# Four rows per partition for the halves that stay local, and other PSUM banks for their transposes, in a four-layer graph network

## The chip, the cores and the metric

One Trainium2 chip, one NeuronCore. The metric is the device time of one execution in microseconds, lower is better. The kernel before takes 4006.18 us, the median of 3 runs (3997.16 to 4008.76).

## What is computed

x holds 100000 rows of 128 float32 features; 25000 edges have a source src, a destination dst (sorted) and attributes. Four graph layers follow one another, each added to its input and layer-normalised:

```python
x = layernorm(x + concat([x, mean of x[src] over edges into each node]) @ W + b)      # layer 0
x = layernorm(x + LightGCN with 3 propagations, averaged with its input (x))           # layer 1
x = layernorm(x + GCN: 3 times h @ W, propagate, + b, relu; then a mix; leaky relu)    # layer 2
x = layernorm(x + equivariant message passing with an MLP of the edge lengths (x))     # layer 3
```

Only nodes with an incoming edge see the edges. For all other nodes each layer is a function of the node's own row.

## The kernel before

**Data.** Tiles have C = 500 rows on P = 125 partitions, J = 4 rows each; a pair is two tiles, the halves A and B (b = 0, 1), each with its own buffers. 25 pairs cover the 25000 edges, 100 pairs all nodes. The sums over equal destinations are scans along transposed rows: four TensorE transposes bring 500 gathered rows into one PSUM bank as 128 x 500, VectorE scans them with a mask of run ends, and four transposes bring the sums back.

**Two kinds of rows.** For each of the 25000 sources the kernel also works out what that source row would be without any incoming edge (its local row), for each layer. The tables of later layers, table[3] to table[7] in HBM, have 2 x 25000 rows: the lower half has the edge results (stored from e_out), the upper half, from row E on, the local rows. A gather by slot_or_local takes an edge result where the source has one and otherwise the local row, whose index comes from col["own"]. In rounds 1 to 3 the gathers use slot_or_zero, and sources without an edge name one row of zeros.

**Rounds.** Round 0 (about 60 to 600 us) gathers source and destination rows from x, finds the runs, and keeps the source rows in x_src. Rounds 1 to 7 gather from table[r - 1], scan and store table[r]; round 8 does the message passing of layer 3 and scatters the results. Rounds 1, 2, 4, 5 and 6 also carry a chain of three stages over 125 pairs, first the 25 pairs of source rows, which enter in round 1, then 100 pairs of nodes. Stage 1 loads x_in, from x_src or from x, transposes it (ps_xT), multiplies and normalises to x2; stage 2, one pair later, transposes x2 (ps_x2T) and goes through two layers, gcn1 (ps_h1, L863) and gcn2 (ps_h2, L874); stage 3, another pair later, is gcn3 (ps_h3), then u_rows, whose result is x_out. For source pairs the results h1, h2 and h3 are kept as local rows: local_rows(b, i) on TensorE transposes h1T or h2T back, ScalarE's local(b, i) copies it from PSUM to loc[0] or loc[1], and h3_rows copies h3 to loc[2]. The local stores are those of h3 (table[6]), x_out (table[7]), x2, loc[0], loc[1] (tables 3, 4, 5). So in round 1 each half issues seven transfers: the load of x_in, five local stores and that of e_out. In round 2 it is three: x_in, x_out and e_out.

**Order.** Each engine has an order of its own, written out by hand, and waits on semaphores. TensorE in a pair of round 1: gcn3(A), x2_to_cols(A), x_to_cols(A), edge_in(A), gcn1(A), gcn3(B), x2_to_cols(B), sage(A), x_to_cols(B), edge_out(A), local_rows(A,1), gcn2(A), gcn1(B), edge_in(B), sage(B), local_rows(A,2), local_rows(B,1), gcn2(B), edge_out(B), local_rows(B,2). ScalarE: h3(A), x2T(A), xT(A), x_out(B) of the pair before, relu h1(A), h3(B), x2T(B), z(A), xT(B), root, local(A,1), h2(A), h1(B), roots, x_out(A), local(A,2), local(B,1), z(B), h2(B), root, local(B,2). VectorE: scan(A), u_rows(A), u_rows(B), u_scale(A), z_stats(A), e_out(A), scan(B), x2(A), u_scale(B), z_stats(B), e_out(B), x2(B). SyncE issues all plain transfers (L303) in one queue: the loads of the next pair, then for A and for B: h3, x_out, x2, loc[0], loc[1], e_out. Each is cut into partitions 0 to 111 and 112 to 124, two issues. POOL issues four gathers per half (L641), when the transposes have freed g_src.

**The two layouts in HBM.** edge_rows puts row j * 125 + p of a tile at partition p, so each partition has four pieces of 512 B; node_rows puts rows 4p to 4p + 3 there, one piece of 2 KB. Before, x and out go by node_rows, all else by edge_rows.

Of the kernel before, what the change touches and what calls it, by code (L numbers as in the profile page):

```python
# [26 lines left out]
ACT = mybir.ActivationFunctionType  # L27
AX_X = mybir.AxisListType.X

N, E, D = 100000, 25000, 128  # L30
P = 125
J = 4
C = P * J
T = E // P
PAIRS = E // (2 * C)
# [15 lines left out]
SRC, NODE = "source rows", "node rows"  # L51
# [32 lines left out]
def gnn_kernel(nc, a, out):  # L84
    with ExitStack() as ctx:
# [17 lines left out]
        table = [dram(f"table{r}", (E + 1 if r < 3 else 2 * E, D)) for r in range(8)]  # L103
        edge_w = dram("edge_w", (E, D))
        x_src = dram("x_src", (E, D))
# [10 lines left out]
        def early_part(parts, n, dt=F32):  # L116
# [10 lines left out]
        col = {n: sb(f"col_{n}", [P, T]) for n in names}  # L127
# [48 lines left out]
        g_src = [t[0:P] for t in g_src_all]  # L176
        g_dst = [t[0:P] for t in g_dst_all]
        x_in = pair_of("x_in", [P, J, D])
        xT = pair_of("xT", [128, C])
# [6 lines left out]
        x2T = pair_of("x2T", [128, C])  # L186
        h1T = pair_of("h1T", [128, C])
        h2T = pair_of("h2T", [128, C])
# [8 lines left out]
        loc = [pair_of(f"loc{i}", [P, J, D]) for i in range(3)]  # L197
# [33 lines left out]
        ps = {n: ctx.enter_context(nc.psum_tensor(f"ps_{n}", [128, 512], F32))  # L231
              for n in ("xT", "z", "x2T", "h1", "h2", "h3", "e", "r")}
# [5 lines left out]
        def flat(t):  # L238
            return t[:, :, :].rearrange("p j d -> p (j d)")
# [19 lines left out]
        put_xs = pair_sem("put_xs")  # L259
        put_x = pair_sem("put_x")  # L260
        put_loc = pair_sem("put_loc")
# [14 lines left out]
        def wait(eng, name, index, sep=False):  # L276

            if isinstance(index, int) and index < 0:
                return
            (wait_own if sep else lambda e, x, v: e.wait_ge(x, v))(eng, s[name], index + 1)  # L280
# [11 lines left out]
        def cols(name, g):  # L292
            return col[name][:, bass.ds(g * J, J)]

        def edge_rows(t, g, base=0):
            return t[bass.ds(g * C + base, C), :].rearrange("(j p) d -> p j d", p=P)

        def node_rows(t, g):
            return t[bass.ds(g * C, C), :].rearrange("(p j) d -> p j d", j=J)

        def transfer(eng, dst, src, sm):
            for lo, hi in SPLIT:
                eng.dma_start(dst[lo:hi], src[lo:hi]).then_inc(sm, 16)  # L303
# [47 lines left out]
        src_bank = ("xT", "z")  # L351
        dst_bank = ("e", "r")
        find_bank = ("h1", "h2")
        FOUND = J * (P + 1)
        up_bank = ("r", "h3")
        msg_bank = ("xT", "x2T")
# [44 lines left out]
        def _(sp):  # L401
# [66 lines left out]

            def keep_source(k, b):
                wait_dma(sp, got_src[b], k + 1, 16 * J)  # L470
                transfer(sp, edge_rows(x_src, 2 * k + b), g_src[b][:, :, :], put_xs[b])

            def keep_edges(k, b):
                wait(sp, "e_rdy", 2 * k + b, sep=True)
# [22 lines left out]
            def loads(r, k, part):  # L497
                for b in range(2):
                    g = 2 * k + b
                    if part.first:  # L500

                        wait(sp, "x_T", 2 * part.K + b - 2, sep=True)
                        rows_of = edge_rows(x_src, 2 * part.K + b) if part.first == SRC else \
                            node_rows(a["x"], 2 * (part.K - PAIRS) + b)
                        transfer(sp, x_in[b][:, :, :], rows_of, got_x[b])
                    if r in selfs and part.edges:
                        if r == 3:
                            if not isinstance(k, int) or k:
                                wait(sp, "e_var", 2 * PAIRS + g - 2, sep=True)
                        elif r == 7:  # L510
                            wait(sp, "e_w", 2 * g - 3, sep=True)
                        elif r != 4 or not isinstance(k, int) or k:
                            wait(sp, "e_self_T", 2 * (r - 4) * PAIRS + g - 2, sep=True)
                        for i, t in enumerate(selfs[r]):
                            transfer(sp, self_in[i][b][:, :, :], edge_rows(table[t], g), got_self[b])

            def stores(r, k, part):
                for b in range(2):
                    g = 2 * k + b
                    if part.third == SRC:  # L520
                        t = 2 * (part.K - 2) + b
                        wait(sp, "h3_sb", t, sep=True)
                        transfer(sp, edge_rows(table[6], t, E), loc[2][b][:, :, :], put_l3[b])
                    if part.third:
                        t = 2 * (part.K - 2) + b
                        wait(sp, "x_out_rdy", t, sep=True)
                        to = edge_rows(table[7], t, E) if part.third == SRC else node_rows(out, t - 2 * PAIRS)
                        transfer(sp, to, x_out[b][:, :, :], put_x[b])
                    if part.second == SRC:
                        m = 2 * (part.K - 1) + b  # L530
                        for nm in ("x2_rdy", "loc1_sb", "loc2_sb"):
                            wait(sp, nm, m, sep=True)
                        for t, buf in ((3, x2[1 - part.parity][b]), (4, loc[0][b]), (5, loc[1][b])):
                            transfer(sp, edge_rows(table[t], m, E), buf[:, :, :], put_loc[b])
                    if part.edges:
                        wait(sp, "e_rdy", 2 * (r * PAIRS + k) + b, sep=True)
                        transfer(sp, edge_rows(table[r], g), e_out[b][:, :, :], put_e[b])
# [79 lines left out]
        def _(pool):  # L617
            for n, t in index_of.items():
                pool.memset(t[96:128, :], N if n == "out_row" else 0).then_inc(s["pads"], 1)
            for t in e_out_all:  # L620
# [3 lines left out]
            pool.iota(iota_all[:, :], pattern=[[1, P]], base=1, channel_multiplier=0,  # L624
                      allow_small_or_imprecise_dtypes=True).then_inc(s["setup_pool"], 1)

            pool.iota(col["own"][:, :], pattern=[[P, T]], base=E, channel_multiplier=1,
                      allow_small_or_imprecise_dtypes=True).then_inc(s["setup_pool"], 1)
            pool.iota(centre_i[:, :], pattern=[[0, 1]], base=0, channel_multiplier=1
                      ).then_inc(s["setup_pool"], 1)  # L630
# [81 lines left out]
        def _(pe):  # L712
# [8 lines left out]
            def to_rows(bank, src):  # L721
                for j in range(J):
                    i = nc.tensor.transpose(rows(bank)[:, j, :], src[:, j * P:(j + 1) * P], ident[:, :])  # L723
                return i
# [55 lines left out]
            def body(r, k, part):  # L780
# [48 lines left out]
                def x_to_cols(b):  # L829
                    if not part.first:  # L830
                        return
                    n = n0 + b
                    wait(pe, "x_T_sb", n - 1)
                    if r in (1, 4) and b == 0 and isinstance(k, int):
                        wait(pe, "e_rdy", 2 * K - 1)
                    wait_dma(pe, got_x[b], part.K + 1, LOAD)
                    to_cols("xT", lambda j: x_in[b][:, j, :]).then_inc(s["x_T"], 1)
# [9 lines left out]
                def x2_to_cols(b):  # L847
                    if not part.second:
                        return
                    m = m0 + b  # L850
                    wait(pe, "x2_T_sb", m - 1)
                    wait(pe, "x2_rdy", m)
                    to_cols("x2T", lambda j: x2[1 - part.parity][b][:, j, :]).then_inc(s["x2_T"], 1)

                def gcn1(b):
                    if not part.second:
                        return
                    m = m0 + b
                    wait(pe, "h1_sb", m - 1)
                    if r < 3:  # L860
                        wait(pe, "loc1_sb", m - 1 if part.second == SRC else 2 * PAIRS - 1)
                    wait(pe, "x2_T_sb", m)
                    mm(ps["h1"][:, 0:C], w_gcn[0][:, :], x2T[b][:, :], start=True, stop=True  # L863
                       ).then_inc(s["h1_ps"], 1)

                def gcn2(b):
                    if not part.second:
                        return
                    m = m0 + b
                    wait(pe, "h2_sb", m - 1)  # L870
                    if r < 3:
                        wait(pe, "loc2_sb", m - 1 if part.second == SRC else 2 * PAIRS - 1)
                    wait(pe, "h1_sb", m)
                    mm(ps["h2"][:, 0:C], w_gcn[1][:, :], h1T[b][:, :], start=True, stop=True  # L874
                       ).then_inc(s["h2_ps"], 1)
# [9 lines left out]
                def local_rows(b, i):  # L885

                    if part.second != SRC:
                        return
                    wait(pe, f"h{i}_sb", m0 + b)
                    to_rows(f"h{i}", (h1T, h2T)[i - 1][b]).then_inc(s[f"loc{i}_ps"], 1)  # L890

                A, B = 0, 1
                if not part.beside:
# [149 lines left out]
        def _(act):  # L1043
            def f(out_, in_, func, bias=0.0, scale=1.0):
                return nc.scalar.activation(out_, in_, func, bias=bias, scale=scale)  # L1045
# [46 lines left out]
            def body(r, k, part):  # L1092
# [38 lines left out]
                def local(b, i):  # L1131

                    if part.second == SRC:
                        wait(act, f"loc{i}_ps", m0 + b)
                        wait_dma(act, put_loc[b], part.K - 1, 3 * LOAD)
                        f(flat(loc[i - 1][b]), ps[f"h{i}"][0:P, :], ACT.Copy).then_inc(s[f"loc{i}_sb"], 1)

                def h3_rows(b):

# [767 lines left out]
```

## Time and profile before

| | us |
|---|---|
| median of 3 runs | 4006.18 |
| profiled execution | 4007.15 |
| its span, first to last instruction | 4005.3 |
| PE busy | 2824.9 (71%) |
| DVE busy | 3044.4 (76%) |
| ACT busy | 2083.0 (52%) |
| POOL busy | 2225.8 (56%) |
| hardware DMA queue (SyncE's), share of 16 engines | 40.4% |
| software DMA queue (POOL's gathers and scatters) | 21.1% |

PE is TensorE, DVE VectorE, ACT ScalarE, POOL GpSimd, SP SyncE; a q behind a name is the engine's sequencer. Idle time stands in brackets before an instruction, with the one that ended it. The shares are means over rounds that have different limits, so they are read by round. Line numbers are those of the kernel; L1045 is ScalarE's one helper, L718, L723 and L729 are TensorE's transposes and row products.

### The profile page before, as it was taken

What the parts mean: (1) busy time and instruction counts of PE and PEld (TensorE: products, weight loads), DVE (VectorE), ACT (ScalarE), POOL (GpSimd) and SP (SyncE); (2) the same over time, 40 slices, a digit from 0 to 9 for tenths busy, and PEclk for the clock granted to TensorE, in tenths of its full rate; (3) what the DMA queues carried; (4) which work ended last, traced back from release to release, by engine and by line L of the source; (5) the groups of instructions that cost most, each with busy time, mean ns of one, the idle gap of its engine ahead of it and who ended that gap; (6) DMA issues with size and microseconds to landing.
All of it is one profiled execution on the core that took longest, in us unless ns stands there. A gap on an engine that the chain in (4) does not pass through costs nothing.

```text
span 4005.3 us, 79256 instructions
## 1 busy us (share of the span) xinstructions
PE 2824.9 (71%) x16452; PEld 2201.1 (55%) x16452; DVE 3044.4 (76%) x10179; ACT 2083.0 (52%) x5343; POOL 2225.8 (56%) x2217
## 2 busy tenths in 40 slices
PE   3677768888888862326999899989999332366665
PEld 3666666666566642224776676767677222245454
DVE  6888784777678967775888588877888788676776
ACT  1111125777689961214787677777777555311111
POOL 4777764444355645552555355544554556477776
PEclk9887778999999985556999999999999655577777
DMA  4455447999887879995555555555555566433332
GB/s 97 137 146 138 135 120 154 228 230 238 200 157 153 153 145 166 180 172 146 166 162 169 141 159 165 161 151 146 168 161 159 138 151 158 115 100 99 98 98 78
DMA packets 839621, 604.85 MB, mean 151 GB/s; under 512 B 90945, under 2 KB 754161, under 8 KB 839456
## 3 DMA queue, kind: packets, MB, share of 16 engines
q1 hardware_dynamic: 769136, 461.46, 40.4%
q0 software_dynamic: 70400, 142.50, 21.1%
q14 instruction: 61, 0.50, 0.0%
q8 instruction: 24, 0.39, 0.0%
HBM read 348.97 MB, written 256.46 MB: 151 GB/s over the span
## 4 chain that ended last, share of the span: by engine, by line
DVE 32%; issue 18%; POOL 12%; PE 11%; ACT 9%; DMA 8%; SPq 6%; DVEq 2%; ACTq 1%; POOLq 0%
DVE run L1608 6%; SPq L303 5%; POOL g_src L641 5%; POOL out_dram L696 4%; DVE u_st L1509 4%; DVE v_sb L1652 3%; DVE v_sb L1649 3%; DMA loc<-table 3%; POOL g_dst L641 2%; PE ps_e L815 2%; DVE z_st L1509 2%; DMA table<-loc 2%; ACT e_out L1045 2%; DVE u_mv L1512 2%; ACT x_out L1045 2%
## 5 line engine op out<-in xcount | busy, mean ns | idle before, releaser
L641 POOL DMA_INDIRECT g_src<-table,index_slot_or_local x1000 | 992.4, 992 | 922.6 <-PE ps_e L718 534.3
L641 POOL DMA_INDIRECT g_src<-table,index_slot_or_zero x600 | 617.6, 1029 | 617.7 <-PE ps_e L718 226.0
L1608 DVE TENSOR_TENSOR_SCAN run<-mask,run,ps_e 128x500 f32<-128x500 f32 (+1 forms) x250 | 313.2, 1253 | 241.5 <-PE ps_e L718 213.7
L1045 ACT ACTIVATE x_out<-v_sb,u_nb,u_rs 125x128 f32<-125x128 f32 x1000 | 413.0, 502 | 0.0
L723 PE MATMUL ps_r<-ident,run 128*125 128x128 f32 x400 | 92.5, 369 | 364.2 <-DVE run L1608 364.1
L863 PE MATMUL ps_h<-x2T,w_gcn 128*128 128x500 f32 x500 | 265.6, 613 | 95.7 <-ACT x2T L1045 48.5
L723 PEld LDWEIGHTS ps_r<-ident,run 128*125 128x125 f32 x400 | 73.4, 252 | 413.0 <-DVE run L1608 401.3
L874 PE MATMUL ps_h<-h1T,w_gcn 128*128 128x500 f32 x500 | 258.7, 599 | 53.8 <-ACT h1T L1045 29.0
L729 PEld LDWEIGHTS ps_h<-w_gcn,h2T 128*125 128x125 f32 x2000 | 257.8, 190 | 68.3 <-issue 63.4
L718 PE MATMUL ps_e<-ident,g_src 125*128 125x125 f32 x1200 | 216.5, 311 | 108.9 <-DMA g_src<-table,index_slot_or_local 80.5
L729 PEld LDWEIGHTS ps_z<-w_sage_self,xT 128*125 128x125 f32 x2000 | 254.9, 191 | 37.1 <-issue 34.5
L729 PE MATMUL ps_h<-w_gcn,h2T 128*125 128x128 f32 x2000 | 266.2, 277 | 4.3 <-issue 3.6
L641 POOL DMA_INDIRECT g_src<-in_x_dram,index_src x200 | 209.7, 1049 | 103.5 <-issue 58.8
L718 PEld LDWEIGHTS ps_e<-ident,g_src 125*128 125x128 f32 x1200 | 160.8, 162 | 189.2 <-issue 84.9
L729 PE MATMUL ps_z<-w_sage_self,xT 128*125 128x128 f32 x2000 | 264.5, 276 | 0.0
L641 POOL DMA_INDIRECT g_dst<-in_x_dram,index_dst x200 | 204.9, 1025 | 61.0 <-issue 58.2
L1509 DVE BATCH_NORM_STATS2 z_st<-z_sb 125x6 f32<-125x128 f32 x1000 | 218.0, 280 | 25.2 <-ACT z_sb L1045 25.0
L696 POOL DMA_INDIRECT out_dram<-e_out,index_out_row x200 | 197.9, 990 | 68.9 <-issue 60.0
L1045 ACT ACTIVATE h2T<-ps_h,b_col 128x500 f32<-128x500 f32 x250 | 172.3, 689 | 122.4 <-PE ps_h L874 122.4
L1509 DVE BATCH_NORM_STATS2 u_st<-v_sb 125x6 f32<-125x128 f32 x1000 | 218.1, 281 | 8.5
L1045 ACT ACTIVATE e_out<-ps_e,col_dv 125x128 f32<-125x128 f32 x600 | 171.0, 368 | 60.3 <-PE ps_e L817 58.7
L815 PEld LDWEIGHTS ps_e<-w_gcn,xdT 128*125 128x125 f32 x1200 | 142.7, 187 | 93.2 <-DVE xdT L1615 92.6
(283 smaller groups left out, 7455.0 us busy)
## 6 DMA issues: line engine op xcount, KB each, us to landing
table<-e_out SPq DMA_DIRECT2D x400, 224.0 KB
g_dst<-table SPq DMA_DIRECT2D x300, 224.0 KB
x_in<-in_x_dram SPq DMA_DIRECT2D x200, 224.0 KB
out_dram<-x_out SPq DMA_DIRECT2D x200, 224.0 KB
table<-loc SPq DMA_DIRECT2D x150, 224.0 KB
loc<-table SPq DMA_DIRECT2D x150, 224.0 KB
g_src<-table,index_slot_or_local POOLq DMA_INDIRECT x1000
work<-in_dst_ext_dram SPq DMA_DIRECT2D x50, 250.5 KB
```

Source lines behind the costliest of these rows:

```text
L303: eng.dma_start(dst[lo:hi], src[lo:hi]).then_inc(sm, 16)
L641: pool.indirect_dma_start(out=dst[:, j, :], out_offset=None, in_=src, in_offset=bass.IndirectOffsetOnAxis(ap=index[:, j:j + 1], axis=0)).t ...
L696: pool.indirect_dma_start(out=out, out_offset=bass.IndirectOffsetOnAxis(ap=target[:, j:j + 1], axis=0), in_=e_out_all[b][:, j, :], in_offs ...
L718: i = nc.tensor.transpose(ps[bank][:, j * P:(j + 1) * P], src(j), ident[0:P, 0:P])
L723: i = nc.tensor.transpose(rows(bank)[:, j, :], src[:, j * P:(j + 1) * P], ident[:, :])
L729: i = mm(rows(bank)[:, j, :], lhs[:, j * P:(j + 1) * P], w, start=(j == 0 if bias is not None else True), stop=bias is None, skip_group_ch ...
L815: mm(rows(bank)[:, j, :], run_self[b][:, j * P:(j + 1) * P], w_gcn[r - 4][:, :], start=j == 0, stop=False, skip_group_check=True)
L863: mm(ps["h1"][:, 0:C], w_gcn[0][:, :], x2T[b][:, :], start=True, stop=True).then_inc(s["h1_ps"], 1)
L874: mm(ps["h2"][:, 0:C], w_gcn[1][:, :], h1T[b][:, :], start=True, stop=True).then_inc(s["h2_ps"], 1)
L1045: return nc.scalar.activation(out_, in_, func, bias=bias, scale=scale)
L1509: q.inc(v.bn_stats(sts[:, j, :], x[:, j, :]))
L1608: v.tensor_tensor_scan(run[b][:, :], mask[:, bass.ds(g * C, C)], ps[e_bank(r, b)][:, 0:C], run[1 - b][:, C - 1:C], ALU.mult, ALU.add).then ...
```

## The change

Two things are changed. The local halves of tables 3 to 7 and x_src are stored by node_rows rather than edge_rows, x_src is loaded the same way, and col["own"] gives the new places: the row of partition p and column j of tile g lies at E + 500 g + 4 p + j. The SBUF side is as before. And the transposes of local_rows go to other PSUM banks: h1 to ps_x2T, h2 to ps_xT, instead of ps_h1 and ps_h2; the waits follow the banks. The waits of gcn1 and gcn2 for the copies of local rows go, those of x2_to_cols(A) and x_to_cols(A) for the last such copy of the pair before come, and local_rows waits for whoever read its new bank last.

```diff
-        def edge_rows(t, g, base=0):
-            return t[bass.ds(g * C + base, C), :].rearrange("(j p) d -> p j d", p=P)
-
-        def node_rows(t, g):
-            return t[bass.ds(g * C, C), :].rearrange("(p j) d -> p j d", j=J)
+        def edge_rows(t, g):
+            return t[bass.ds(g * C, C), :].rearrange("(j p) d -> p j d", p=P)
+
+        def node_rows(t, g, base=0):
+            return t[bass.ds(g * C + base, C), :].rearrange("(p j) d -> p j d", j=J)
...
         find_bank = ("h1", "h2")
+        local_bank = ("x2T", "xT")
         FOUND = J * (P + 1)
...
                 wait_dma(sp, got_src[b], k + 1, 16 * J)
-                transfer(sp, edge_rows(x_src, 2 * k + b), g_src[b][:, :, :], put_xs[b])
+                transfer(sp, node_rows(x_src, 2 * k + b), g_src[b][:, :, :], put_xs[b])
...
                         wait(sp, "x_T", 2 * part.K + b - 2, sep=True)
-                        rows_of = edge_rows(x_src, 2 * part.K + b) if part.first == SRC else \
+                        rows_of = node_rows(x_src, 2 * part.K + b) if part.first == SRC else \
                             node_rows(a["x"], 2 * (part.K - PAIRS) + b)
...
                         wait(sp, "h3_sb", t, sep=True)
-                        transfer(sp, edge_rows(table[6], t, E), loc[2][b][:, :, :], put_l3[b])
+                        transfer(sp, node_rows(table[6], t, E), loc[2][b][:, :, :], put_l3[b])
                     if part.third:
...
                         wait(sp, "x_out_rdy", t, sep=True)
-                        to = edge_rows(table[7], t, E) if part.third == SRC else node_rows(out, t - 2 * PAIRS)
+                        to = node_rows(table[7], t, E) if part.third == SRC else node_rows(out, t - 2 * PAIRS)
                         transfer(sp, to, x_out[b][:, :, :], put_x[b])
...
                         for t, buf in ((3, x2[1 - part.parity][b]), (4, loc[0][b]), (5, loc[1][b])):
-                            transfer(sp, edge_rows(table[t], m, E), buf[:, :, :], put_loc[b])
+                            transfer(sp, node_rows(table[t], m, E), buf[:, :, :], put_loc[b])
                     if part.edges:
...
-            pool.iota(col["own"][:, :], pattern=[[P, T]], base=E, channel_multiplier=1,
+            pool.iota(col["own"][:, :].rearrange("p (g j) -> p g j", j=J), pattern=[[C, 2 * PAIRS], [1, J]], base=E,
+                      channel_multiplier=J,
                       allow_small_or_imprecise_dtypes=True).then_inc(s["setup_pool"], 1)
...
                     wait(pe, "x_T_sb", n - 1)
+                    if r < 3 and b == 0 and part.second:
+                        wait(pe, "loc2_sb", n - 3 if part.third in (SRC, None) else 2 * PAIRS - 1)
                     if r in (1, 4) and b == 0 and isinstance(k, int):
...
                     wait(pe, "x2_T_sb", m - 1)
+                    if r < 3 and b == 0:
+                        wait(pe, "loc1_sb", m - 1 if part.third in (SRC, None) else 2 * PAIRS - 1)
                     wait(pe, "x2_rdy", m)
...
                     wait(pe, "h1_sb", m - 1)
-                    if r < 3:
-                        wait(pe, "loc1_sb", m - 1 if part.second == SRC else 2 * PAIRS - 1)
                     wait(pe, "x2_T_sb", m)
...
                     wait(pe, "h2_sb", m - 1)
-                    if r < 3:
-                        wait(pe, "loc2_sb", m - 1 if part.second == SRC else 2 * PAIRS - 1)
                     wait(pe, "h1_sb", m)
...
                     wait(pe, f"h{i}_sb", m0 + b)
-                    to_rows(f"h{i}", (h1T, h2T)[i - 1][b]).then_inc(s[f"loc{i}_ps"], 1)
+                    if b:
+                        wait(pe, f"loc{i}_sb", m0)
+                    elif i == 1:
+                        wait(pe, "x2_T_sb", m0 + 1)
+                    else:
+                        wait(pe, "x_T_sb", m0 + 3)
+                    to_rows(local_bank[i - 1], (h1T, h2T)[i - 1][b]).then_inc(s[f"loc{i}_ps"], 1)
...
                         wait_dma(act, put_loc[b], part.K - 1, 3 * LOAD)
-                        f(flat(loc[i - 1][b]), ps[f"h{i}"][0:P, :], ACT.Copy).then_inc(s[f"loc{i}_sb"], 1)
+                        f(flat(loc[i - 1][b]), ps[local_bank[i - 1]][0:P, :], ACT.Copy).then_inc(s[f"loc{i}_sb"], 1)
...
```

## Rows read from the trace of the kernel before

**Rows 1.** Stretches: length, busy PE, PEld, DVE, ACT, POOL; clock, DMA share, GB/s

```profile
632.00:1060.00 428.00, 347.18 (x2214) 271.30 (x2214) 315.07 (x1136) 297.40 (x652) 200.54 (x192) 0.97 0.97 224
1100.00:1448.00 348.00, 299.12 (x1895) 228.01 (x1893) 301.48 (x1148) 307.31 (x798) 195.50 (x192) 0.99 0.80 152
```

**Rows 2.** VectorE's scans from ps_e: 625-670, 625-1085, 1200-1400 us; duration, first and last start

```profile
L1608 DVE TENSOR_TENSOR_SCAN run<-mask,run,ps_e x3: 1253/1255/1255, 633.7 to 660.1; 128x500 f32<-128x500 uint8 x3
...
L1608 DVE TENSOR_TENSOR_SCAN run<-mask,run,ps_e x25: 1253/1255/1257, 633.7 to 1050.9; 128x500 f32<-128x500 f32 x22, 128x500 f32<-128x500 uint8 x3
...
L1608 DVE TENSOR_TENSOR_SCAN run<-mask,run,ps_e x15: 1247/1253/1255, 1207.0 to 1395.8; 128x500 f32<-128x500 f32 x15
```

**Rows 3.** Waits, 700 to 1000 us, engines and SyncE: us in total, times, longest

```profile
ACT loc L1045 <- DMA table<-loc: 44.5, 19, 3.3
...
PE ps_h L863 <- ACT loc L1045: 29.7, 15, 2.7
...
SPq L274 <- ACT x_out L1045: 15.4, 24, 1.2
```

**Rows 4.** Timeline of one step of round 1, all engines: start, duration, [idle before]

```profile
929.63 1.25 DVE L1608 TENSOR_TENSOR_SCAN run<-mask,run,ps_e 128x500 f32<-128x500 f32 x1 [1.72 <-PE ps_e L718]
...
934.01 0.60 ACT L1045 ACTIVATE loc<-ps_h 125x512 f32<-125x512 f32 x1 [2.16 <-DMA table<-loc]
...
934.71 0.69 DVE L1649 SCALAR_TENSOR_TENSOR v_sb<-loc 125x512 f32<-125x512 f32 x1 [1.13 <-ACT loc L1045]
...
939.30 1.63 ACT L1045 ACTIVATE x_out<-v_sb,u_nb,u_rs 125x128 f32<-125x128 f32 x4
...
942.62 0.68 ACT L1045 ACTIVATE h2T<-ps_h,b_col 128x500 f32<-128x500 f32 x1 [0.26 <-PE ps_h L874]
...
944.09 0.60 ACT L1045 ACTIVATE loc<-ps_h 125x512 f32<-125x512 f32 x1
...
945.41 0.59 PE L718 MATMUL ps_xT<-ident,x_in 125*128 125x125 f32 x4
...
946.75 1.25 DVE L1608 TENSOR_TENSOR_SCAN run<-mask,run,ps_e 128x500 f32<-128x500 f32 x1 [1.57 <-PE ps_e L718]
946.83 1.09 SPq L303 DMA_DIRECT2D table<-loc  x2
...
951.05 0.60 ACT L1045 ACTIVATE loc<-ps_h 125x512 f32<-125x512 f32 x1 [2.15 <-DMA table<-loc]
```

**Rows 5.** DMA queues, 700 to 1000 us: packets, MB, share of 16 engines

```profile
q1 hardware_dynamic: 125087, 60.56, 69.7%
q0 software_dynamic: 4350, 8.92, 28.6%
```

**Rows 6.** DMA queues, 1200 to 1400 us (round 2)

```profile
q0 software_dynamic: 3826, 7.86, 45.5%
q1 hardware_dynamic: 24841, 22.77, 35.0%
```

**Rows 7.** DMA queues, 2000 to 3000 us (rounds 4 to 6)

```profile
q1 hardware_dynamic: 171365, 126.54, 42.6%
q0 software_dynamic: 15416, 31.59, 12.6%
```

**Rows 8.** The hardware DMA queue, 1300.2 to 1302 us (round 2)

```profile
q1 hardware_dynamic: 146, 0.24, 35.7%
```

**Rows 9.** SyncE's issues in rounds 1 and 2: duration ns min/median/max, first, last start

```profile
L303 SPq DMA_DIRECT2D table<-loc x204: 312/420/1197, 702.4 to 998.8; - x102
...
L303 SPq DMA_DIRECT2D out_dram<-x_out x60: 321/333/345, 1203.8 to 1398.6; - x60
```

**Rows 10.** Round 0: POOL's gathers (0 to 600 us), their DMA queue (100 to 600 us)

```profile
L641 POOL DMA_INDIRECT g_dst<-in_x_dram,index_dst x200 | 204.9, 1025 | 61.0 <-issue 58.2 <-DMA x_src<-g_src 2.4 <-PE ps_r L718 0.3
...
q0 software_dynamic: 11641, 23.85, 19.6%
```

**Rows 11.** Waits in round 8, 3500 to 3980 us

```profile
PE ps_e L718 <- DMA g_src<-table,index_slot_or_local: 51.2, 22, 2.5
```

## The prediction, made before the changed kernel ran

> **What bounds the kernel now.** I read the page first: the DMA row of its slices has one plateau where the compute engines are busy too, about 630 to 1060 us. That is round 1, the first of the rounds after the setup round. The view of busy time by stretches compares it with round 2, which does the same chain on node rows [rows 1]: in round 1 the 16 DMA engines are busy 97% of the time and move 224 GB/s, while TensorE, VectorE and ScalarE are at 81%, 74% and 69%; in round 2 the DMA share is 80% and VectorE and ScalarE reach 87 and 88%. The granted clock is 0.97 and 0.99, so TensorE is near its upper level in both and the clock plays no part.
>
> Scans are issued once per half, so their records count the pairs. The 25 of round 1 out of ps_e start between 633.7 and 1050.9 us; the third starts at 660.1 [rows 2]. The 22 steps after it take (1050.9 - 660.1) / 22 = 17.76 us each. The first ones are short because the local stores have not begun. In round 2 fourteen steps between 1207.0 and 1395.8 give 13.49 us.
>
> The view of waits for 700 to 1000 us, 17 steps, names what is late [rows 3]: ScalarE waits 44.5 us, 2.6 us a pair, for stores table<-loc to land, and 29.7 us of TensorE waiting for ScalarE's loc stand behind it. SyncE's queue has hardly a pause. The timeline of one step shows the place [rows 4]. At 934.01 ScalarE starts the copy h3_rows(B), after waiting 2.16 us for the store of the same buffer one pair earlier; VectorE's u_rows(B) at 934.71 stood 1.13 us for that. From there it goes over VectorE's statistics to ScalarE's x_out(A), 939.30 to 940.93, and to SyncE: its store of x_out(A) waits for that, and its store of h3(B), five transfers further down its queue, starts at 946.83. The next h3_rows(B) gets it at 951.05, 4.2 us later. The loop is closed after 17.0 us. Transfers carry three parts of it: SyncE's issue time, the landing, and the load that fills the 16 engines.
>
> **Part 1, the rows.** Six of the seven transfers per half change from 512 B pieces to 2 KB pieces: the load of x_in from x_src and the stores of h3, x_out, x2, loc1, loc2. Only the e_out store stays. No byte is added or removed. What does a transfer of 500 rows, 0.256 MB, cost the 16 engines?
> - 512 B: the hardware queue moves 60.56 MB in 69.7% of 16 x 300 us = 3346 engine-us, which is 18.1 MB per engine-ms [rows 5], 0.88 us a transfer.
> - 2 KB, from round 2, where x_in and x_out move so: 22.77 MB in 35.0% of 3200 = 1120 engine-us [rows 6]. Its 30 e_out stores, 7.68 MB, take 424 at the rate above; 15.09 MB remain in 696: 21.7 MB per engine-ms, 0.74 us.
> - 2 KB, from rounds 4 to 6: 126.54 MB in 6816 engine-us [rows 7]; 254 transfers of the 512 B kind (120 e_out, 120 g_dst, 14 edge_w) are 65.0 MB and take 3592, so the other 61.5 MB take 3224: 19.1, 0.84 us. Half of both samples are loads.
> - 2 KB, mostly stores of x_out, 1.8 us of round 2: 0.24 MB in 35.7% of 28.8 = 10.3 engine-us [rows 8]: 23.3, 0.69 us.
>
> Ten of the twelve per pair are stores, so I take 0.70 us; the ends are 0.69 and 0.84. The gathers are the other term. Their queue holds 28.6% in round 1, 5.0 us a pair [rows 5], and 45.5% of 13.49 = 6.1 us in round 2 [rows 6], with the same 8 gathers: many of their indices name the one zero row, and engines with less else to do stand longer at it. So the load per pair goes from 14 x 0.88 + 5.0 = 17.3 us (the 17.76 at 97 to 98%) to 12 x 0.70 + 2 x 0.88 + 5.0 = 15.2, or 16.3 with 6.1 for the gathers. The ends are 12 x 0.69 + 1.8 + 5.0 = 15.0 and 12 x 0.84 + 1.8 + 6.1 = 18.0, which would be no gain at all. The middle of 15.2 and 16.3, at a 98% share, is 16.1 us.
>
> The Trainium skill ("DMA: Bandwidth & Descriptors", Specifications) puts the smallest piece for line rate at 512 B, by which both shapes would cost the same and part 1 would give nothing. This case's 0.88 against 0.69 to 0.84 us does not agree with it, though the row of rounds 4 to 6 comes near.
>
> SyncE: the median loc issue takes 420 ns in round 1 and the x_out issue of the 2 KB kind 333 in round 2 [rows 9]; full queues cost, not shape. The 12 loc issues of a pair alone save 12 x 0.087 = 1.0 us of SyncE's time, whose one wait, for x_out, is 15.4 / 17 = 0.9 us a pair [rows 3]. The loop above holds 14 issues of all kinds, about 0.5 us. The landing of 4.2 us loses what stood ahead of it in the queues: five or six transfers of 0.18 us less each, minus what the issue has already gained, 0.5 to 1 us. Loop: 17.0 - 0.5 - 0.75 = 15.8 us, in line with 16.1.
>
> In round 0 the 50 stores to x_src change too. There POOL, which issues gathers back to back, has waited 2.4 us in all for them [rows 10], so the price is nothing, and 2.4 us is the most that could come back. Other rounds meet the changed halves only in gathers, below.
>
> **Part 2, the banks.** The transposes of h1 and h2 move to ps_x2T and ps_xT. No instruction is added. Freed: gcn1(B) no longer waits for the copy of loc1(A), 29.7 / 17 = 1.7 us a pair [rows 3], and gcn2(B) no longer for that of loc2(A). What that is worth: behind gcn2(B) ScalarE's h2T(B) at 942.62 waited 0.26 us [rows 4], and this lies on the chain x_out(A), h2T(B), local_rows, gcn3(A), transposes of x2, x and g_src, scan at 946.75, for which VectorE stood 1.57 us. The rest of the freed time ends in x_out(A), which waits for VectorE anyway. Without the 1.13 us for h3 the engines' own loop from scan to scan is 946.75 - 929.63 - 1.13 = 16.0 us, and with 0.26 off, 15.7. That floor takes over next. Part 2 alone, with the transfers as before, gives nothing.
>
> Added: local_rows(A,1) waits for the copy x2T(B), and behind it on TensorE stand gcn2(A) and gcn1(B). That copy comes right behind h3_rows(B) on ScalarE, so it ends about 935.1 and the transposes about 935.7, and ScalarE, which then has z, x and a small root to do, asks for them about 936.1: 0.4 us spare. x_to_cols(A) waits for loc2(B), the last copy of the pair, and edge_in(A) and gcn1(A) stand behind it: loc2(B) ends at 944.69 and the transposes start at 945.41, 0.7 us spare [rows 4]. x2_to_cols(A) waits for loc1(B), a copy over 2 us earlier. Bounds for the new waits: nothing, and, if ScalarE's last copy came 1.5 us later, 0.8 us a pair or 18 us. I take nothing, the row being on the near side of both.
>
> **Part 3, the gathers.** In rounds 4 to 8 most indices name a local row; neighbours on the partitions were 512 B apart and are now 2 KB apart. Rows drawn at random from x cost 23.85 MB in 19.6% of 8000 = 1568 engine-us, 15.2 MB per engine-ms [rows 10]; mostly neighbouring ones 31.59 MB in 2016, 15.7 [rows 7]. Nearness buys almost nothing, so distance should cost nothing. The bad bound is the zero row's 7.86 MB in 1456, 5.4 [rows 6]: 3.0 us instead of 1.05 us a half.
>
> **Sum.** 22 steps x (17.76 - 16.1) = 36.5 us, and about two steps' worth, 3.5 us, for the first pairs of round 2, which still store local rows: 40 us. The profiled execution took 4007.15 us (span 4005.3); 4007 - 40 = 3967. The median of the runs is 1 us lower: 3966.
>
> **Rivals.**
> - The engines' loop sets the step, 15.3 to 15.7 us: for it, the price of 0.69 us; against it, the gathers' growth and SyncE with 0.9 us of waiting a pair. 22 x 2.3 + 5 = 55 us: 3951.
> - The piece size hardly matters under load: 0.84 us or more a transfer. For it, the row of rounds 4 to 6 and the page's rule; against it, the two rows of round 2. With 0.84 and 5.0 for the gathers the load is 16.9 and the step 17.3; 9 to 10 us are gained: 3997 (4006 if the shapes cost the same).
> - A new wait eats part: x_to_cols(A) for loc2(B), with edge_in(A) behind it. It counts from 0.7 us later against TensorE than now; at 0.8 us a pair, 22 us of the 40 remain: 3984.
> - Slower: the 2 KB stride makes gathers collide in memory as the zero row does. In round 8 TensorE already waits 51.2 us for g_src [rows 11], so 2 us more a half would give up to 4 x 25 = 100 us, less the 40: 4066. It turns the sign from 1.6 us a pair of round 8 on. The random rows of round 0 speak against it.
>
> **How the numbers follow.** Forecast (15.7 to 16.6 us a step, 3957 to 3977) 0.50; engines' loop 0.20; new wait 0.12; piece size without weight 0.14; strided gathers 0.04. A measurement of this kernel tells 0.3%, 12 us, from no change. The forecast, the loop and the new wait are faster; of the piece-size case 0.11 lies within 0.3% and 0.03 beyond it; of the gathers' case 0.01 lies within and 0.03 is slower: 0.85, 0.12, 0.03. The range leaves out the gathers' case, a fifth of the loop's and most of the piece-size case: 3942 to 3996.
>
> **What the next profile would show.** Round 1: DMA share still 0.95 or more, the hardware queue's pieces of a pair down from 7000 to 2500 and its time near 10.2 us; steps near 16.1 us; ScalarE's wait for table<-loc under 1.5 us a pair; no wait of L863 for loc; loc issues near 340 ns. Rounds 0, 3 and 4 to 8 unchanged within 2 us each, the gathers' queue at 12 to 13% in 2000 to 3000 us. Wrong would be: transfers of the 2 KB kind over 0.8 us each, VectorE standing longer for the transposes of g_src than 1.57 us, or a longer round 8.

## The result and the profile after

The changed kernel takes 3987.23 us, the median of 14 runs (3971.02 to 3997.99), against 4005.63 us (14 runs, 3982.66 to 4008.76): ratio 0.9958, 95% interval 0.9943 to 0.9973. That is 18 us less. The forecast was 3966: the sign was right and the time lies in the range, but the gain was less than half of what was forecast. The profiled execution took 3975.5 us, span 3973.7, which is 12 us below the median, so the two profiles differ by 31.6 us, more than the medians do.

Round 1 by stretches, and its scans out of ps_e (compare [rows 1, 2]); the columns are as there:

```profile
632.00:1045.00 413.00, 342.58 (x2218) 267.41 (x2219) 315.37 (x1136) 294.78 (x654) 192.80 (x192) 0.98 0.91 232
1085.00:1430.00 345.00, 297.92 (x1899) 227.07 (x1897) 302.75 (x1150) 308.64 (x803) 196.70 (x192) 0.99 0.76 154
...
L1616 DVE TENSOR_TENSOR_SCAN run<-mask,run,ps_e x25: 1253/1255/1255, 633.8 to 1034.8; 128x500 f32<-128x500 f32 x22, 128x500 f32<-128x500 uint8 x3
L1616 DVE TENSOR_TENSOR_SCAN run<-mask,run,ps_e x3: 1254/1254/1255, 633.8 to 658.8; 128x500 f32<-128x500 uint8 x3
```

The step is (1034.8 - 658.8) / 22 = 17.09 us: 0.67 us were gained where 1.66 were forecast, 15 us in all (4 of these 22 steps hold a stretch of low clock before and 2 after; without them the step falls by 0.4 us). And the DMA engines are no longer full, 91% instead of 97%. Something else sets the step. The queues of 700 to 1000 us, SyncE's loc issues, and the gathers' queue in rounds 4 to 6 (compare [rows 5, 9, 7]):

```profile
q1 hardware_dynamic: 50850, 62.74, 59.7%
q0 software_dynamic: 4489, 9.20, 31.6%
...
L303 SPq DMA_DIRECT2D table<-loc x211: 321/341/728, 703.7 to 999.9; - x106
...
q0 software_dynamic: 15363, 31.50, 13.1%
```

The hardware queue takes 59.7% of 17.09 = 10.2 us a pair, the forecast number; the packets fell from 125087 to 50850; the issue fell from 420 to 341 ns. The gathers take 31.6%, 5.4 us. Load is 15.6 us, under the step. The waits of the same 300 us (compare [rows 3]):

```profile
ACT loc L1053 <- DMA table<-loc: 44.4, 26, 3.1
PEld ps_xT L725 <- ACT h2T L1053: 27.8, 18, 1.6
...
PE ps_x2T L725 <- ACT x2T L1053: 17.4, 16, 2.1
```

ScalarE still waits 44.4 us for stores to land, 2.5 us a pair as before; the forecast was under 1.5 us a pair, 26 in all. One step of the timeline shows the loop (compare [rows 4]):

```profile
863.25 0.84 SPq L303 DMA_DIRECT2D table<-loc  x2
...
867.61 0.60 ACT L1053 ACTIVATE loc<-ps_h 125x512 f32<-125x512 f32 x1 [2.78 <-DMA table<-loc]
868.11 0.58 ACT L1053 ACTIVATE x2T<-ps_x2T 128x500 f32<-128x500 f32 x1
...
868.83 0.86 PE L725 MATMUL ps_x2T<-ident,h1T 128*125 128x128 f32 x4 [1.85 <-ACT x2T L1053]
869.49 1.88 PE L876 MATMUL ps_h<-h1T,w_gcn 128*128 128x500 f32 x2
871.16 1.72 PE L867 MATMUL ps_h<-x2T,w_gcn 128*128 128x500 f32 x2
...
871.40 0.68 ACT L1053 ACTIVATE h2T<-ps_h,b_col 128x500 f32<-128x500 f32 x1 [0.99 <-PE ps_h L876]
...
873.87 1.63 ACT L1053 ACTIVATE x_out<-v_sb,u_nb,u_rs 125x128 f32<-125x128 f32 x4
...
880.79 0.78 SPq L303 DMA_DIRECT2D table<-loc  x2
...
885.83 0.60 ACT L1053 ACTIVATE loc<-ps_h 125x512 f32<-125x512 f32 x1 [2.50 <-DMA table<-loc]
```

The store of h3(B) needs 4.36 and 5.04 us here from its issue to the copy that waits for it; it was 4.2 in the step shown of before. SyncE's part, from the end of x_out(A) at 875.50 to 880.79, is 5.3 us instead of 5.9. The new wait is visible too: local_rows(A,1) stands 1.85 us for the copy x2T(B), which is late because h3_rows(B) is. And in this step gcn2 and gcn1 take 1.88 and 1.72 us instead of 1.0 and 1.1: TensorE's granted clock is at its lower level, 1.2 GHz, from 869.2 to 872.6.

One step is not the mean. Over the 19 pairs of before and the 20 of after whose h3(B) store is issued between 690 and 1030 us, the three parts of the loop are:

| part of the loop, mean us | before | after |
|---|---|---|
| copy h3_rows(B) to the end of x_out(A) | 6.95 | 6.97 |
| end of x_out(A) to the issue of the h3(B) store (SyncE) | 6.15 | 5.62 |
| issue of the store to the next h3_rows(B) | 4.61 | 4.47 |
| sum | 17.7 | 17.1 |

The copy starts 0.1 us after the store's last arrival on average, in both.

Rounds 4 to 8 differ by no more than 1 us each. Round 3, from its first to its last scan, takes 347 instead of 356 us, where the prediction had it unchanged within 2 us. In the other runs with one zero row it takes 352 to 354 us with the old rows (e2, e3, e14), 342 to 345 with the new ones (e1, e4, e8, e13), and 355 with them in e11. Why is not shown; these 9 us are none of the forecast.

### The profile page after: what moved, and what is told of

It is laid out like the page before. It is cut to its first block, busy times and chain, and to the rows that moved or that the text cites. A ratio compares the mean times of both kernels' runs of the same rounds, so it can differ in the third digit from the quotient of the medians.

```text
span 3973.7 us, 79465 instructions
## 1 busy us (share of the span) xinstructions
PE 2819.2 (71%) x16452; PEld 2195.4 (55%) x16452; DVE 3043.2 (77%) x10179; ACT 2079.5 (52%) x5343; POOL 2220.7 (56%) x2217
## 4 chain that ended last, share of the span: by engine, by line
DVE 33%; issue 18%; POOL 11%; PE 11%; ACT 10%; DMA 8%; SPq 6%; DVEq 2%; ACTq 1%; POOLq 0%
DVE run L1616 6%; SPq L303 5%; POOL g_src L643 5%; POOL out_dram L698 4%; DVE u_st L1517 4%; DVE v_sb L1660 4%; DMA loc<-table 3%; DVE v_sb L1657 3%; POOL g_dst L643 2%; DVE z_st L1517 2%; PE ps_e L817 2%; ACT e_out L1053 2%; DMA table<-loc 2%; ACT x_out L1053 2%; DVE u_mv L1520 2%
## 5 line engine op out<-in xcount | busy, mean ns | idle before, releaser
L643 POOL DMA_INDIRECT g_dst<-in_x_dram,index_dst x200 | 205.8, 1029 | 60.9 <-issue 59.7
```

The costliest lines, as they stand in the source:

```text
L643: pool.indirect_dma_start(out=dst[:, j, :], out_offset=None, in_=src, in_offset=bass.IndirectOffsetOnAxis(ap=index[:, j:j + 1], axis=0)).t ...
```

## The experiments

The step is worked out as above, from the third to the last scan of round 1. "Plain" steps are those of the last 21 of these 22 that no stretch of granted clock 0.5 touches, and the column has their mean; the last column counts the others of the 21 (in e7 each is 1.7 us longer than a plain one). Landing is the time from the first issue of the h3(B) store to its last arrival, a mean over about 20 pairs of 690 to 1030 us. Each ratio is to the kernel before on the same chip in the same series of runs; medians of different series don't compare (before was 3993 us in the series of e1 to e4, 3990 in that of e5 to e8, 4024 in that of e9 to e12 and 3995 in that of e13 and e14). Ratios of different series don't compare closely either: e10's profiled execution is only 3 us shorter than e6's, while their ratios are 1% apart.

| run | median us | ratio (95%) | step | plain steps | landing | with low clock |
|---|---|---|---|---|---|---|
| before | 4005.6 | | 17.76 | 17.42 | 4.5 | 4 |
| the change | 3987.2 | 0.9958 (0.9943 to 0.9973) | 17.09 | 17.0 | 4.4 | 2 |
| e1 rows only | 3976.4 | 0.9954 (0.9939 to 0.9968) | 16.95 | 16.4 | 4.0 | 6 |
| e2 banks only | 3998.6 | 1.0014 (0.9998 to 1.0031) | 17.76 | 17.1 | 4.2 | 7 |
| e3 two h3 buffers, before | 4007.0 | 1.0038 (1.0023 to 1.0053) | 17.97 | 16.8 | out | 11 |
| e4 two h3 buffers, change | 3983.2 | 0.9975 (0.996 to 0.999) | 16.75 | 15.9 | out | 9 |
| e5 125 zero rows, before | 3933.6 | 0.9851 (0.981 to 0.9892) | 16.72 | 16.7 | 3.2 | 1 |
| e6 125 zero rows, change | 3923.5 | 0.9834 (0.9793 to 0.9875) | 16.45 | 16.1 | 3.2 | 8 |
| e7 e6 and two h3 buffers | 3932.0 | 0.9847 (0.9806 to 0.9888) | 16.40 | 15.5 | out | 12 |
| e8 x2T(B) copy first | 3989.2 | 0.9998 (0.9981 to 1.0016) | 17.40 | 16.7 | 4.2 | 10 |
| e9 e7 and extra transposes | 3913.0 | 0.9728 (0.9701 to 0.9754) | 15.55 | 15.6 | out | 0 |
| e10 e6 and extra transposes | 3918.6 | 0.9738 (0.9712 to 0.9763) | 16.13 | 16.2 | 3.2 | 0 |
| e11 change and extra transposes | 4000.4 | 0.9952 (0.9934 to 0.9971) | 17.46 | 17.0 | 4.5 | 3 |
| e12 125 zero rows, rows only | 3929.5 | 0.9773 (0.9746 to 0.9799) | 16.39 | 16.4 | 3.2 | 0 |
| e13 e4 and extra transposes | 3980.2 | 0.9959 (0.9939 to 0.9978) | 16.73 | 16.2 | out | 3 |
| e14 e13 with the old rows | 4014.2 | 1.0055 (1.0036 to 1.0074) | 18.19 | 17.3 | out | 6 |

**The parts apart.** e1 is the diff without the banks and their waits, e2 the banks without the rows.

> The rows change alone, banks as before. Theory S (the new wait of local_rows(A,1) for the copy x2T(B), which stands on ScalarE behind h3_rows(B) and its DMA wait, gives back part of the gain): without that wait the step of round 1 is 16.1 to 16.5 us, 3975 us or less, faster than the full change. Theory L (the landing of the h3 store is fixed by what the gathers do to the DMA engines, not by the load, and closes a loop with SyncE and ScalarE; the banks matter little): the step is again near 17.0 us and the time within 6 us of the full change, 3984 to 3994. ScalarE's wait for table<-loc near 2.5 us a pair.

> The bank change alone, rows as before. My prediction gave it nothing as long as the transfers bind: 4003 to 4008 us. Theory S: the new wait behind the late h3 copy costs 0.3 to 1 us a pair, 4010 to 4025. Theory L: 0 to 0.3 us a pair either way, 3999 to 4008.

The rows carry the whole gain: 0.9954 alone, as much as with the banks. The banks alone are worth nothing (1.0014, the interval holds 1). Neither theory gets a clear verdict from the totals. The plain steps say more, 16.4 without the new banks against 17.0 with them, which speaks for the wait behind x2T(B); but e1's gathers also happened to take 25.9% where the change's took 31.6%, and e2's plain steps are shorter than those of before. One profile each does not settle this.

**The landing taken out.** Two buffers per half for the local rows of h3, one for even and one for odd pairs:

```diff
+        def h3_of(part, b):
+            return (loc[2] if part.third == SRC and part.parity == 0 else h3_sb)[b]
...
-                            wait_dma(act, put_l3[b], part.K - 2, LOAD)
+                            wait_dma(act, put_l3[part.parity][b], part.K - 2 - part.parity, LOAD // 2)
```

> The kernel before with two buffers per half for the local rows of h3 (loc[2] and h3_sb in turn), so that h3_rows(B) never waits for the store one pair earlier; five pairs of round 1 are peeled instead of three. If the DMA load binds before (17.3 us a pair of transfers), the step stays at 17.3 to 17.8 and the wait moves to loc[0] and loc[1]: within 5 us of before. Theory L, in its strong form (the loop over the landing binds before too, load only follows): step 16.3 to 17.0, 15 to 30 us faster than before.

> The full change with two h3 buffers per half. Theory L: with the landing out of the loop the step falls to the engines' own 15.6 to 16.1 us, 20 to 30 us below the full change, near 3962. Theory D (the DMA load of 15.6 us at a share that cannot reach 98% binds at 17.0): the step stays within 0.3 us of 17.0 and the time within 6 us of 3987.

With the old rows it brings nothing, even 0.4% more. The DMA share of 680 to 1030 us is 0.99, which fits a load that binds, as the prediction had it; but 11 steps hold a low-clock stretch too and the plain ones fall to 16.8, so this run does not separate the two. With the new rows plain steps fall from 17.0 to 15.9, which is theory L's number, but the time does not follow (0.9975): 9 steps hold a low-clock stretch. Neither theory had reckoned with that.

**The gathers' one zero row.** In rounds 1 to 3 most gather indices name the single row of zeros. 125 zero rows, one per partition:

```diff
-        table = [dram(f"table{r}", (E + 1 if r < 3 else 2 * E, D)) for r in range(8)]
+        table = [dram(f"table{r}", (E + P if r < 3 else 2 * E, D)) for r in range(8)]
-                sp.dma_start(table[r][E:E + 1, :], zero_row[:, :]).then_inc(s["setup_out"], 16)
+                sp.dma_start(table[r][E:E + P, :], zero_row[:, :]).then_inc(s["setup_out"], 16)
-                st.inc(v.tensor_scalar(col["c7"][:, :], col["c7"][:, :], float(E), None, ALU.add))
+                st.inc(v.tensor_scalar(col["c7"][:, :], col["c7"][:, :], zero_off[:, 0:1], None, ALU.add))
```

(zero_off holds E + p; the subtraction of E ahead of it is changed alike.)

> The kernel before with 125 zero rows in tables 0 to 2 instead of one, one per partition, so that the gathers of rounds 1 to 3 no longer meet in one row; nothing else is changed and the result stays the reference's. Theory L (landing of the stores is set by gather packets that stand at the one zero row): the gathers' queue falls from 5.0 to 2 to 2.5 us a pair, the h3 store lands in 3.3 to 3.7 us after its issue instead of 4.4, and round 1's step falls from 17.8 to 16.2 to 16.6 us although its pieces still have 512 B. Round 3, whose DMA share is 0.93, falls from 356 us to 280 to 310. In all 60 to 100 us. If the zero row is not what makes gather packets long, nothing changes by more than 10 us.

> The full change with 125 zero rows. Theory L: step of round 1 15.7 to 16.1 us, the rows then save only 0.3 to 0.6 us a pair against the 125-row version of before, 7 to 14 us, since the load (12.3 against 14.5 us) binds in neither. Theory D (load): the step would be the engines' 15.7 here and about 16 there.

The queues of 700 to 1000 us, e5 first, then e6:

```profile
q1 hardware_dynamic: 131871, 63.85, 78.0%
q0 software_dynamic: 4544, 9.32, 11.1%
```

```profile
q1 hardware_dynamic: 52463, 64.79, 69.2%
q0 software_dynamic: 4638, 9.51, 11.0%
```

The gathers' 28.6 and 31.6% fall to 11%, the landing from 4.4 to 3.2 us, and the step of the old rows falls by 1.0 us without a piece being larger. Round 3 goes from 356 to 313 us in e5 and 314 in e6. So the landing was long because the engines that carry the store also stood with gather packets at one row; without these it is the same, 3.2 us, with pieces of either size. e5 itself missed what was expected of it, if not by much: a step of 16.72 us for 16.2 to 16.6, 57 us in all for 60 to 100, and round 3 just above its 280 to 310. In e6 the step was 16.45 us for 15.7 to 16.1. From e5 to e6 the step falls by 16.72 - 16.45 = 0.3 us, the lower end of what was expected, but for rows and banks together, and the totals (0.9851 and 0.9834) do not tell the two apart. The hardware queue's own price rose (11.4 us a pair in e6 against 10.2); why is not shown.

**The copy order.** ScalarE's x2T(B) ahead of h3_rows(B) in rounds 1 and 2:

```diff
-                h3_rows(B)
-                x2_cols(B)
+                if r < 3:
+                    x2_cols(B)
+                    h3_rows(B)
```

> The full change with ScalarE's copy x2T(B) ahead of h3_rows(B) in rounds 1 and 2, so that local_rows(A,1) no longer stands behind the late h3 store. Theory S: TensorE's wait for x2T before ps_x2T (17.4 us in 17 pairs) goes and the step falls from 17.1 by 0.3 to 0.8 us, 7 to 17 us in all. Theory L: the loop goes through h3_rows(B), VectorE, x_out(A) and SyncE and not through local_rows; under 4 us either way.

TensorE's wait for x2T ahead of ps_x2T is gone from its waits, the plain steps are 16.7 instead of 17.0, and the time is no better than before the change (0.9998): 10 steps hold a low-clock stretch. What the freed time on TensorE is worth by itself this run does not show.

**The clock.** e7 joins the two h3 buffers and the zero rows.

> The full change with 125 zero rows and two h3 buffers per half. If landing and load were all that stood over the engines' own loop, the step is 15.4 to 15.8 us. If the granted clock of TensorE takes its part (with two h3 buffers alone it was at the lower level in 41 us of round 1, against 17 us in the full change), the step stays at 16 us or more with a clock of 0.95 or less in round 1.

The step did not fall, since 12 steps of 17.2 us stand among 9 of 15.5. Stretches of e7, then TensorE's timeline around its fall at 739.7 us:

```profile
700.00:739.00 39.00, 34.18 (x227) 26.50 (x225) 33.56 (x128) 32.25 (x72) 21.61 (x22) 1.00 0.85 261
739.00:744.00 5.00, 4.73 (x25) 4.32 (x25) 2.33 (x10) 2.26 (x6) 0.00 (x0) 0.66 0.88 303
```

```profile
737.20 0.70 PE L733 MATMUL ps_r<-ident,run 128*125 128x128 f32 x4 [0.41 <-DVE run L1626]
739.27 0.89 PE L733 MATMUL ps_xT<-ident,h2T 128*125 128x128 f32 x4 [1.37 <-ACT h2T L1061]
739.95 2.04 PE L739 MATMUL ps_h<-w_gcn,h2T 128*125 128x128 f32 x8
```

In nearly every pair TensorE stands for 0.4 us and then, right before local_rows(B,2), for 1.4 us. In some of them the clock then drops to 1.2 GHz, gcn3(A) takes 2.04 us instead of 1.04, and it lies on the chain to the next scan, so the step loses 1.7 us. The longer of the two idle times came with the new banks. TensorE's wait for h2T ahead of local_rows(B,2) in 700 to 1000 us is, before (the line of after stands above: 27.8 us in 18 pairs),

```profile
PEld ps_h L723 <- ACT h2T L1045: 6.8, 13, 0.5
```

which is 0.33 us a pair of TensorE's idle time before, and in e1, e5 and e12 as well, against 1.3 to 1.4 us in the change, e2, e6, e7 and e8 (and in e3, where two h3 buffers go with the old banks). The extra work goes into that idle time:

```diff
+                    if b and i == 2:
+                        wait(pe, "loc2_sb", m0)
+                        for j in range(8):
+                            nc.tensor.transpose(rows("xT")[:, j % J, :], ident[:, 0:P], ident[:, :])
                     wait(pe, f"h{i}_sb", m0 + b)
```

> The run with 125 zero rows and two h3 buffers, and 8 extra TensorE transposes of the identity (0.9 us) into ps_xT ahead of local_rows(B,2), where TensorE idles 1.4 us in every pair; ps_xT is rewritten right after, so the result stays. Without them 12 of 21 steps held a stretch at the lower clock and took 17.2 us, the other 9 took 15.5. Theory C (that idle time lets the clock fall, and the fall costs 1.7 us a step): at most 3 such stretches in round 1, step 15.5 to 15.7, 15 to 20 us faster than the run without. If the clock does not depend on it: the same count of stretches, step 16.4 or more.

> The full change with 125 zero rows and the 8 extra transposes. Without them 8 of 21 steps held a stretch at the lower clock, step 16.45. Theory C: step 15.9 to 16.1, 8 to 12 us faster. Otherwise no difference, or slower by up to 2 us where local_rows(B,2) is delayed.

> The full change and the 8 extra transposes alone, one zero row as in the change. The profile of the full change had 2 stretches at the lower clock, so what can be won is 2 to 4 us; the loop over the landing of the h3 store (4.4 us) stays. Theory L: step 16.8 to 17.1, within 5 us of the full change. A gain of 15 us or more would say that the clock took most of what was missing to the forecast.

> The rows change with 125 zero rows and the banks as before: what the bank change is worth where transfers do not bind. My prediction's engines' loops were 16.0 us with the old banks and 15.7 with the new: 0.3 us a pair, 7 us slower than the full change with 125 zero rows (ratio to before about 0.985). If the new waits cost as much as they give, the two are within 3 us.

e9's scans and its stretch 680 to 1030 us, and e7's stretch for comparison:

```profile
L1630 DVE TENSOR_TENSOR_SCAN run<-mask,run,ps_e x25: 1254/1255/1256, 638.5 to 1003.0; 128x500 f32<-128x500 f32 x20, 128x500 f32<-128x500 uint8 x5
...
680.00:1030.00 350.00, 328.47 (x2186) 258.71 (x2185) 297.55 (x1066) 280.87 (x619) 172.24 (x167) 1.00 0.85 260
```

```profile
680.00:1030.00 350.00, 311.55 (x1969) 249.51 (x1967) 279.53 (x1013) 271.36 (x598) 172.62 (x168) 0.94 0.81 250
```

All 21 steps are plain and the step is 15.55 us: the clock theory holds, and the engines' loop is near the 15.7 where the prediction had put it. e9 has the lowest time, 0.9728 of before. In e10 and e12, in the same series and with no low stretch in the 21 steps of either, the bank change (with its extra transposes) is worth 0.26 us a step, 0.9738 against 0.9773; forecast were 0.3. That they agree does not bear out the working, which compared the engines' own loops: the landing is still in both. ScalarE's wait for it in 700 to 1000 us, e10 first, then e12:

```profile
ACT loc L1060 <- DMA table<-loc: 27.4, 19, 2.3
...
ACT loc L1049 <- DMA table<-loc: 23.0, 18, 2.2
```

And without the extra transposes the new banks bring nothing here either: the step of e6 is 16.45 us, 16.1 in plain steps and 8 with low clock, that of e12 16.39 with none. With the one zero row (e11) the extra transposes change nothing, as theory L said.

**The load itself.**

> The full change, one zero row, with two h3 buffers and the 8 extra transposes: landing and clock are both out, the DMA load is that of the full change (10.2 us of plain transfers, 5.5 to 5.8 of gathers, 16.0 a pair). If load then sets the step as my prediction had it, 15.9 to 16.3 us; if the engines' loop does, 15.6. Against the full change 15 to 25 us less in round 1.

> The same with the old rows of 512 B (new banks, two h3 buffers, 8 extra transposes): load 12.4 + 5.5 = 17.9 us a pair. If load binds here and nothing else does, the step is 17.6 to 18.0, and the rows are worth 1.6 to 1.9 us a pair, the gain that was forecast, 35 us. If the step is 16.5 or less, the load never was the bound.

Stretch 680 to 1030 us and queues of 700 to 1000 us, e13, then e14:

```profile
680.00:1030.00 350.00, 312.11 (x2083) 250.63 (x2082) 274.98 (x1006) 264.81 (x584) 172.30 (x168) 0.98 0.98 246
...
q1 hardware_dynamic: 52182, 64.46, 61.0%
q0 software_dynamic: 4608, 9.45, 36.1%
```

```profile
680.00:1030.00 350.00, 292.63 (x1926) 234.88 (x1925) 254.53 (x930) 247.62 (x542) 160.07 (x155) 0.97 1.01 228
...
q1 hardware_dynamic: 122422, 59.28, 67.8%
q0 software_dynamic: 4309, 8.82, 32.4%
```

Both are full, 0.98 and 1.01. Load per pair is 10.2 + 6.0 = 16.2 and 12.3 + 5.9 = 18.2 us, and the steps are 16.73 and 18.19. Here the rows are worth 1.46 us a step, 0.96% of the time (1.0055 to 0.9959), close to the 1.66 us that had been forecast, once the landing of one store is not in the way. Of the 1.46 us 1.1 are in the plain steps (17.3 and 16.2), the rest goes with 6 low-clock steps against 3. Both steps are above what was expected (15.9 to 16.3 and 17.6 to 18.0), and e14 is slower than before: against before e13 gains no more than the change alone does (0.9959 and 0.9958).

## Why the prediction was right in sign and wrong in size

- **What a 2 KB transfer costs** was right: 12 x 0.70 + 2 x 0.88 = 10.2 us a pair, measured 10.2. The rule of the Trainium skill ("DMA: Bandwidth & Descriptors", Specifications: line rate from 512 B on) does not agree with these queues: 14 transfers of the old shape took 12.4 us (69.7% of 17.76), 12 of the new with two old ones 10.2.
- **The gathers' growth** was right too: 5.0 to 5.4 in the change, and 6.0 in e13, against 6.1 at the upper end.
- **The step that failed is the loop through the landing**, set at "17.0 - 0.5 - 0.75 = 15.8 us, in line with 16.1". Two of its terms were off. The 17.0 was read from a single step, and a short one: on average the loop took 17.7 us, as long as the step. And the prediction said "The landing of 4.2 us loses what stood ahead of it in the queues", 0.5 to 1 us; the landing lost 0.1, from 4.5 to 4.4 us on average, no more than it scatters (4.2 in e2, 4.0 in e1). SyncE's 0.5 us came as forecast. So the loop is 17.7 - 0.5 - 0.1 = 17.1 us, the load fell below it, and the DMA share of 91% instead of 95% or more says so. What stretches the landing is the gather packets at the zero row: without them it is 3.2 us (e5, e6) at either piece size. The 36.5 us of the sum rest on the mis-set 16.1; measured were 17.09, and 15 us.
- **"Full queues cost, not shape"**, said of SyncE's issue time, is not what the runs show. The median loc issue is 432 ns with the old rows in e5, at a DMA share of 0.89, and 354 ns with the new ones in e13, at 0.98. The forecast of 340 ns came true (341) for another reason than the one given.
- **The new wait of local_rows(A,1)** was priced at nothing because ScalarE had 0.4 us to spare. That spare was read from a step in which the copy h3_rows(B) was 2.2 us late. At 2.8 us late it was gone: TensorE waits 17.4 us in 17 pairs, and h2T(A) behind it 0.99 us in the step shown. e8 takes this wait away and the plain steps fall by 0.3 us. Its worth in the total stays open, as e8's time is not below that of the change.
- **The clock "plays no part"** was not quite true even of before and of the change, with 4 and 2 of 21 steps touched: plain steps fall by 0.4 us from one to the other, so 0.25 of the 0.67 us gained go with the two steps fewer. It fails clearly in e4, e6, e7 and e8, with 8 to 12 such steps, of 17.2 us against 15.5 in e7. The Trainium skill ("TensorE: Matmul & The Clock Gate", A second HAM failure mode: psum-queue depth-cycling) describes such swings in a kernel whose TensorE idles briefly between groups of matmuls. e7 against e9 agrees with it here, 16.40 against 15.55 us a step.
- **The gathers over the new stride** cost nothing, as forecast: 13.1% against 12.6% in rounds 4 to 6, and round 8 waits 48.7 us for g_src instead of 51.2. **The banks** are worth nothing with the transfers as they are (e2), as forecast. With 125 zero rows they are worth 0.26 us a step with the extra transposes (e10, e12) and nothing without (e6, e12; one profile each): they also open the 1.4 us of TensorE's idle time ahead of local_rows(B,2), which the prediction had not seen.

## What to carry to other kernels

Behind a full DMA queue there can be two bounds: the load, which a better piece size lowers, and the landing time of one store in a loop of waits, which it need not lower; work out the loop with the landing as it stands, and ask which packets of other queues stand in the same engines. Average such a loop over many steps before taking off what a change saves; one step in a timeline can be 0.7 us short. Many gather indices that name one row of HBM can cost more than any piece size: give each partition its own copy. When waits are taken off TensorE, look at the granted clock of the next profile before believing in a new bound; here a little useless work in its idle time was worth 0.85 us a step (e9 against e7).

## What was not expected of the hardware

- Spreading one zero row over 125 cut the gathers' queue from 28.6 to 11.1% in 700 to 1000 us and the whole time by 1.5%, over three times what the change itself brought.
- A 0.256 MB transfer is not cheaper when gathers are: in e6, with the gathers at 11.0% instead of 31.6%, the hardware queue took 11.4 us a pair against 10.2 in the change.
- TensorE's low-clock stretches follow one another at the pace of the steps they lengthen: seven in a row in e7, each in a step of 17.1 to 17.3 us.
